# LayerNorm, sparse attention product and block-diagonal product: activations and weights laid out features first, LayerNorm applied behind the products

**Trace summary.** The page is one execution under the profiler, slowest core; times in us unless marked ns, Lnnn a source line. Parts: engine busy times, 40 slices in busy tenths (PEclk is TensorE's granted clock), DMA queues, the critical chain, the costliest instruction groups (busy, mean ns, idle before and its releaser), DMA issues.

```text
span 1358.0 us, 20228 instructions; the slowest of 8 cores (1347.2 to 1358.0 us)
## 1 busy us (share of the span) xinstructions
PE 1269.1 (93%) x7425; PEld 634.7 (47%) x7425; DVE 669.7 (49%) x930; ACT 721.6 (53%) x570; POOL 177.4 (13%) x280
## 2 busy tenths in 40 slices
PE   4787777789999999999999999999999999999998
PEld 2333323334455555555555555555555555555553
DVE  1232111104256655566666566566566555666663
ACT  0000001003367677777677776777776777776771
POOL 4343434444100000000000000000000000000000
PEclk9789988999999999999999999999999999999999
DMA  9999999999935544445444455444455444554410
GB/s 137 147 153 168 171 172 154 172 164 173 151 63 110 114 95 94 96 104 111 110 94 94 97 109 111 104 94 94 101 111 113 96 94 94 106 110 110 95 32 32
DMA packets 87600, 154.45 MB, mean 114 GB/s; under 512 B 7376, under 2 KB 54480, under 8 KB 79568
## 3 DMA queue, kind: packets, MB, share of 16 engines
q0 software_dynamic: 62160, 109.10, 52.3%
q1 hardware_dynamic: 25344, 44.05, 9.5%
HBM read 245.43 MB, written 16.78 MB: 193 GB/s over the span
## 4 chain that ended last, share of the span: by engine, by line
PE 82%; DMA 15%; issue 1%; DVE 1%; POOL 1%; ACT 0%; DVEq 0%; POOLq 0%; ACTq 0%
PE pA L210 33%; PE pA L212 33%; DMA w1b<-w_in 12%; PE pX L145 9%; PE pA L183 8%; DMA pb<-w_in 2%; DMA b2row<-b_in 1%; DVE Ab L302 0%; POOL pb L363 0%; POOL w1b L382 0%; DVE pb L243 0%; DVE fmb L241 0%; POOL pb L372 0%; DVE gs L278 0%; DVE b2B L294 0%
## 5 line engine op out<-in xcount | busy, mean ns | idle before, releaser
L210 PE MATMUL pA<-Ab,xnT 128*128 128x512 bf16 x2048 | 777.2, 379 | 1.8 <-DVE Ab L302 1.8
L212 PE MATMUL pA<-WmT,xnT 128*128 128x512 bf16 x2048 | 777.2, 379 | 0.0
L210 PEld LDWEIGHTS pA<-Ab,xnT 128*128 128x128 bf16 x2048 | 200.6, 98 | 229.6 <-issue 3.4
L212 PEld LDWEIGHTS pA<-WmT,xnT 128*128 128x128 bf16 x2048 | 200.6, 98 | 227.3 <-issue 1.1
L183 PE MATMUL pA<-w2T,w1b 128*128 128x512 bf16 x1024 | 247.7, 400 | 49.1 <-DMA w1b<-w_in 43.5
L252 DVE TENSOR_REDUCE stt<-xb 128x1 f32<-128x4096 bf16 x64 | 282.4, 4412 | 3.3 <-DMA xb<-x_in 3.3
L343 ACT ACTIVATE xn<-xb,stt 128x4096 bf16<-128x4096 bf16 x64 | 243.3, 3802 | 6.0
L332 ACT ACTIVATE xn<-xb 128x4096 bf16<-128x4096 bf16 x64 | 230.6, 3603 | 28.4 <-DMA xb<-x_in 24.2
L228 DVE COPY xnT<-pX 128x1024 bf16<-128x1024 bf16 x256 | 164.9, 686 | 108.8 <-PE pX L145 108.5
L183 PEld LDWEIGHTS pA<-w2T,w1b 128*128 128x128 bf16 x1024 | 101.0, 102 | 192.0 <-issue 95.4
L335 ACT ACTIVATE stt<-stt 128x1 f32<-128x1 f32 x64 | 18.9, 295 | 270.6 <-DVE stt L257 270.6
(11 more groups left out here) (28 smaller groups left out, 275.7 us busy)
## 6 DMA issues: line engine op xcount, KB each, us to landing
xb<-x_in POOLq DMA_DIRECT2D x62, 1024.0 KB, 8.9
w1b<-w_in POOLq DMA_DIRECT2D x160, 192.0 KB, 10.9
xrs<-xres_in SPq DMA_DIRECT2D x64, 256.0 KB, 6.0
out_t<-os SPq DMA_DIRECT2D x64, 256.0 KB, 5.8
smt<-sm_in SPq DMA_DIRECT2D x32, 256.0 KB, 8.5
pb<-w_in POOLq DMA_DIRECT2D x16, 256.0 KB, 15.3
pb<-W_in POOLq DMA_DIRECT2D x16, 256.0 KB, 10.8
fmu<-fm_in SPq DMA_DIRECT2D x16, 128.0 KB, 8.2
```

Source lines behind the costliest of these rows:

```text
L210: t.matmul(pY[:, :], xw, Ab32[:, sc, :], start=(sc == 0), stop=(sc == SC - 1))
L212: i = t.matmul(pF[:, :], xw, WmT32[:, sc, :], start=(sc == 0), stop=(sc == SC - 1))
```

**Old kernel.**

| what | value |
|---|---|
| time, median of 3 runs | 1360.03 us (1357.47 to 1361.92) |
| the profiled execution's own time, span of its slowest core | 1359.55 us, 1358.0 us |
| TensorE (PE) busy | 1269.1 us, 93% of the span |
| VectorE (DVE) busy | 669.7 us, 49% |
| ScalarE (ACT) busy | 721.6 us, 53% |
| GpSimd (POOL) busy | 177.4 us, 13% |
| mean granted TensorE clock of that core | 0.981 of full |
| DMA share, 0 to 300 us / 500 to 1100 us | 0.97 to 1.12 / 0.48 |

**Computes.**

```python
def reference(x, w1, w2, b2, sparse_mask, W, mask):      # x: (2, 4096, 4096) f32
    m = mean(x, -1); v = var(x, -1)
    xn = (x - m) / sqrt(v + 1e-5)
    attn = einsum('ds,td->st', w1, w2) * sparse_mask     # 4096 x 4096
    y = gelu(einsum('bds,st->bdt', xn, attn) + b2)       # exact Gelu
    f = einsum('bsh,oh->bso', xn, W * mask)
    return x + y + f
```

**Modification.** x and the weights are rearranged on the host so that features (the summed index) lie on the partitions: a chunk of x arrives as 128 x 4096 with element `c*128 + k` of partition p holding feature `c*128 + p` of token k. TensorE no longer transposes. The products take the raw x. With r = 1/sd and m the mean of a token, `xn @ Ab` = r (x @ Ab - m colsum(Ab)), and likewise for W, so the column sums of both matrices are made once (accumulated in `acc`, summed over the partitions by a product with ones), and per chunk ScalarE scales them and the bias, GpSimd adds them, Gelu takes r as its scale, and the second product's evacuation multiplies by r. The sums over features are now sums over the 32 blocks in the free dimension (a strided `tensor_reduce` of x and one of its squares, which ScalarE writes in f32), then over the partitions, for four chunks at a time: 32 x 32 transposes and a reduce on VectorE, the sums split into three bf16 parts, and one small product with a permutation matrix. The attention matrix is built in 8 blocks of 512 columns over all eight PSUM banks. The first six chunks' products with `Ab` run ahead of any product with W, then their six products with W run interleaved, while W arrives and is masked; from then on each chunk has its 32 products with `Ab` and then its 32 with W, in seven rotating banks. x has eight buffers.

The core of the diff, added lines alone (`psum` banks are `ps`, W's masked matrix is `WmT`):

```diff
...
+NB = 8
+EARLY = 6
+XS = 8
+NQ = 8
+NGR = RC // 4
+UB = 7
...
+        def xt(j):
+            s = j % XS
+            if s < 2:
+                return xi[:, s * D:(s + 1) * D]
+            if s < 6:
+                return w2T[:, (s - 2) * D:(s - 1) * D]
+            return w1r[:, (s - 6) * D:(s - 5) * D]
...
+            def y_product(i):
+                bank_free(y_unit(i))
+                t.wait_ge(x_ld[i % XS], x_count(i))
+                for c in range(SC):
+                    if i == 0 and c >= 28:
+                        t.wait_ge(a_ev, c + 1)
+                    m = t.matmul(unit_bank(y_unit(i))[:, :], xt(i)[:, c * 128:(c + 1) * 128],
+                                 Ab32[:, c, :], start=(c == 0), stop=(c == SC - 1))
+                m.then_inc(unit_mm, 1)
+            def f_product(i):
+                bank_free(f_unit(i))
+                for c in range(SC):
+                    m = t.matmul(unit_bank(f_unit(i))[:, :], xt(i)[:, c * 128:(c + 1) * 128],
+                                 WmT32[:, c, :], start=(c == 0), stop=(c == SC - 1))
+                m.then_inc(unit_mm, 1)
...
+            t.matmul(ps[7][:, :], ones[:, :], acc[:, :],
+                     start=True, stop=True).then_inc(small_mm, 1)
+            for i in range(1, EARLY):
+                y_product(i)
+            for c in range(SC):
+                if c % 4 == 0:
+                    t.wait_ge(w_mask, c // 4 + 1)
+                for i in range(EARLY):
+                    if c == 0:
+                        bank_free(f_unit(i))
+                    m = t.matmul(unit_bank(f_unit(i))[:, :], xt(i)[:, c * 128:(c + 1) * 128],
+                                 WmT32[:, c, :], start=(c == 0), stop=(c == SC - 1))
+                    if c == SC - 1:
+                        m.then_inc(unit_mm, 1)
+                if c == 24:
+                    group_product(0)
+            for i in range(EARLY, RC):
+                y_product(i)
+                f_product(i)
+                if i == 6:
+                    t.wait_ge(small_ev, 2)
+                    t.wait_ge(accw_op, SC)
+                    t.matmul(ps[7][:, :], ones[:, :], acc[:, :],
+                             start=True, stop=True).then_inc(small_mm, 1)
+                elif i == 7:
+                    group_product(1)
+                elif i % 4 == 0:
+                    group_product(i // 4)
...
+            def a_evacuate(k):
+                v.wait_ge(a_mm, k + 1)
+                v.wait_ge(sm_ld[k % 6], 16 * (k // 6 + 1))
+                v.tensor_tensor(Ab32[:, k, :], ps[(k // 4 % 2) * 4 + k % 4][:, :], auxs(k),
+                                ALU.mult).then_inc(a_ev, 1)
+            def a_accumulate(k):
+                v.wait_ge(a_ev, k + 1)
+                if k == 0:
+                    v.tensor_copy(acc[:, :], Ab32[:, 0, :]).then_inc(acc_op, 1)
+                else:
+                    v.wait_ge(acc_op, k)
+                    v.tensor_tensor(acc[:, :], acc[:, :], Ab32[:, k, :],
+                                    ALU.add).then_inc(acc_op, 1)
+            def mask(q):
+                v.wait_ge(W_ld[q % 3], 16 * (q // 3 + 1))
+                v.wait_ge(fm_ld[q % 3], 16 * (q // 3 + 1))
+                w = WmT[:, q * 2048:(q + 1) * 2048]
+                v.tensor_tensor(w, w, fms[:, (q % 3) * 2048:(q % 3 + 1) * 2048],
+                                ALU.mult).then_inc(w_mask, 1)
+            def sums(src, dst, read):
+                v.tensor_reduce(dst, src.rearrange("p (c k) -> p k c", k=128),
+                                AX.X, ALU.add).then_inc(read, 1)
+            def statistics(j):
+                v.wait_ge(x_ld[j % XS], x_count(j))
+                sums(xt(j), S[:, (j % 4) * 128:(j % 4 + 1) * 128], x_sum)
+                v.wait_ge(x_sq, j + 1)
+                sums(xsq, S[:, 512 + (j % 4) * 128:512 + (j % 4 + 1) * 128], xsq_read)
...
+            def group_first(g):
+                v.wait_ge(x_sum, 4 * g + 4)
+                v.wait_ge(xsq_read, 4 * g + 4)
+                T = part[:, 0:1024]
+                step(v.transpose(T, S[:, :]))
+                after()
+                step(v.tensor_reduce(R[:, :], T.rearrange("p (b k) -> p b k", k=32),
+                                     AX.X, ALU.add))
+                after()
+                R8 = R.ap().rearrange("p (b j) -> p b j", j=4)
+                Rr8 = Rr.ap().rearrange("p (b j) -> p b j", j=4)
+                R38 = R3.ap().rearrange("p (b x j) -> p b x j", x=3, j=4)
+                if g >= 1:
+                    v.wait_ge(small_mm, group_small(g - 1) + 1)
+                step(v.tensor_copy(R38[:, :, 0, :], R8))
+                after()
+                step(v.tensor_tensor(Rr8, R8, R38[:, :, 0, :], ALU.subtract))
+                after()
+                step(v.tensor_copy(R38[:, :, 1, :], Rr8))
+                after()
+                v.tensor_tensor(R38[:, :, 2, :], Rr8, R38[:, :, 1, :],
+                                ALU.subtract).then_inc(r3_set, 1)
+            def group_second(g):
                 if g == 0:
+                    v.wait_ge(c_ld[1], 16)
+                v.wait_ge(small_mm, group_small(g) + 1)
+                v.tensor_tensor(Pd[:, :], ps[7][:, 0:96], diag[:, :],
+                                ALU.mult).then_inc(small_ev, 1)
+                v.wait_ge(small_ev, group_small(g) + 1)
+                if g >= 3:
+                    v.wait_ge(prep_v, 4 * (g - 2))
+                    v.wait_ge(gelu_done, 4 * (g - 2))
+                step(v.tensor_reduce(st(g, TOT, 8), Pd.ap().rearrange("p (b k) -> p b k", k=12),
+                                     AX.X, ALU.add))
+                after()
+                step(v.tensor_scalar(st(g, NEGM), st(g, TOT), -1.0 / D, None, ALU.mult))
+                step(v.tensor_scalar(st(g, EX2E), st(g, TOT + 4), 1.0 / D, EPS,
+                                     ALU.mult, ALU.add))
+                after()
+                step(v.tensor_tensor(st(g, MSQ), st(g, NEGM), st(g, NEGM), ALU.mult))
+                after()
+                v.tensor_tensor(st(g, VAR), st(g, EX2E), st(g, MSQ),
+                                ALU.subtract).then_inc(var_set, 1)
+                v.wait_ge(sd_set, g + 1)
+                step(v.reciprocal(st(g, RSTD), st(g, SD)))
+                after()
+                v.tensor_tensor(st(g, NMR), st(g, NEGM), st(g, RSTD),
+                                ALU.mult).then_inc(st_set, 1)
+            def y_evacuate(i):
+                v.wait_ge(unit_mm, y_unit(i) + 1)
+                v.wait_ge(u_op, 2 * EARLY + i - EARLY + 1)
+                v.tensor_tensor(ybs(i), unit_bank(y_unit(i))[:, :], ybs(i),
+                                ALU.add).then_inc(y_ev, 1)
+            def f_evacuate(i):
+                v.wait_ge(unit_mm, f_unit(i) + 1)
+                v.wait_ge(st_set, i // 4 + 1)
+                if i < EARLY:
+                    v.wait_ge(xr_ld[i % 6], 16)
+                else:
+                    v.wait_ge(pre_op, 2 * (i + 1))
+                v.scalar_tensor_tensor(auxs(i), unit_bank(f_unit(i))[:, :], sti(i, RSTD),
+                                       auxs(i), ALU.mult, ALU.add).then_inc(f_ev, 1)
+            v.memset(ones[:, :], 1.0).then_inc(ones_set, 1)
...
+            for i in range(8, RC):
+                if i + 4 < RC:
+                    statistics(i + 4)
+                    if i % 4 == 3:
+                        group_first(i // 4 + 1)
+                if i % 4 == 0:
+                    group_second(i // 4)
+                y_evacuate(i)
+                f_evacuate(i)
...
+            def square(j):
+                s.wait_ge(x_ld[j % XS], x_count(j))
+                if j == 0:
+                    s.wait_ge(a_mm, 32)
+                else:
+                    s.wait_ge(xsq_read, j)
+                s.activation(xsq, xt(j), AF.Square).then_inc(x_sq, 1)
...
+            def prepare(i):
+                s.wait_ge(st_set, i // 4 + 1)
+                if i == 0:
+                    s.wait_ge(c_ld[0], 16)
+                if i < EARLY:
+                    if i >= 2:
+                        s.wait_ge(u_op, 2 * (i - 1))
+                    s.activation(two(tv, i), csA[:, :], AF.Identity,
+                                 scale=sti(i, NEGM)).then_inc(prep_v, 1)
+                    s.activation(two(tb, i), b2B[:, :], AF.Identity,
+                                 scale=sti(i, SD)).then_inc(prep_b, 1)
+                else:
+                    s.wait_ge(pre_op, 2 * (i - 5))
+                    s.activation(ybs(i), csA[:, :], AF.Identity, scale=sti(i, NEGM))
+                    s.wait_ge(u_op, 2 * EARLY if i < EARLY + 2 else 2 * EARLY + i - EARLY - 1)
+                    s.activation(two(tb, i), b2B[:, :], AF.Identity,
+                                 scale=sti(i, SD)).then_inc(prep_b, 1)
+                    s.wait_ge(pre_op, 2 * (i - 1))
+                    s.activation(two(tv, i), csW[:, :], AF.Identity,
+                                 scale=sti(i, NMR)).then_inc(prep_v, 1)
```

(402 more changed lines are left out.)

347 lines of the change are left out of this document (69 added, 278 removed).

**Estimate beforehand.** TensorE bounds the kernel before; after the change VectorE does, at 14.7 us per chunk. The sum 275 + 20 + 6 x 13.8 + 58 x 14.7 + 10 gives about 1240 us, range 1185 to 1700 us.

**Outcome.** New time over old: 1.2121, so slower.

The kernel after takes 1649.59 us (median of 4 runs, 1648.05 to 1680.91) against 1360.97 us for the kernel before, measured beside it: a ratio of 1.2121, 95% interval 1.2089 to 1.2154. It is slower by a fifth. The run of 1680.91 us is a slow one (cores 0 and 1 took over 1676 us, at a granted clock of 0.83 in place of 0.86), and the ratio is of fast runs alone.

The account below looks back on a forecast made before the run.

Parts of the forecast that it names:

- the price of those sums: On VectorE, per chunk: sums of x and its squares at 4.41 us each if strides cost nothing, 8.8 us together.
- half rate: VectorE's strided reads at half speed: two sums 17.6 us, chunk 23.5 us, kernel about 1700 us; chance of slower 0.40.
- the start of the second stage: First six chunks behind the weights: 6 x 13.8 us by TensorE's products, plus 20 us for masking W and first statistics.
- VectorE would be the limit: Behind the first chunks: VectorE needs 14.7 us per chunk, just above TensorE's 13.8 us.
- The weight stage: Ahead of the first product of x: ends at 275 us, from 221 us of products plus about 50 us for transfers.
- 20 us for masking W and the first statistics: Behind the weights: work hidden before the change now comes after them and adds 20 us.

**Why the prediction was wrong.**

- **The main cause.** The sums for LayerNorm's statistics read elements 256 or 512 bytes apart, and that takes a sum on VectorE from 4.41 to 7.1 us. With as many sums reading neighbours instead (so of other elements than LayerNorm's) and nothing else changed the kernel took 1318.31 us in place of 1649.59 us, 0.9693 of the kernel before. Two sums in each of 64 chunks put 5.4 us on VectorE per chunk, and VectorE sets the pace: between 467 and 1600 us it waits for no product of TensorE.
- **The step that failed** was the price of those sums. The prediction put them at 4.41 us "if strides cost nothing", the duration of the contiguous sum of before, which gave 14.7 us per chunk and 1240 us in all. It named the other case, half rate, with 17.6 us for two sums and about 1700 us; measured were 14.2 us for two sums, a slowdown by 1.6, and 1649.59 us. Neither price had a row, as the kernel before has no read at such a distance; the forecast took the lower one and gave slower a chance of 0.40. That 1649.59 us lies near the 1700 us is partly luck: with its 23.5 us per chunk the prediction's own sum comes to 1751 us, and with the sums as measured (20.1 us per chunk) to 1554 us, mainly because the start of the second stage was sized too low.
- **That VectorE would be the limit was right.** With contiguous sums four chunks take 61.6 us, 15.4 us each, near the 14.7 us forecast; TensorE's products of one chunk need 13.8 us. VectorE waits for no product in that kernel between 490 and 1230 us. So even without the strides most of the 1.8 us per chunk that the transposes had taken is not won: before, chunks followed at 15.60 us.
- **The weight stage was right.** The forecast was 275 us for its end; the first product of x starts at 267.28 us, against 353.81 us before. It had allowed 221 us for products and about 50 us for transfers; up to there TensorE was busy for 229 us and idle for 38 us. The 86.5 us won are more than the whole gain of 42 us that the kernel with contiguous sums has.
- **The start of the second stage was sized too low.** By the prediction's sum, VectorE would take the second product of chunk 8 out of its bank (the chunk's last step there) at 275 + 20 + 83 + 3 x 14.7 = 422 us. It did at 541.65 us, and with contiguous sums at 489.17 us, so 67 us of the excess are not the strides'. The prediction priced the first six chunks by TensorE's products, 13.8 us each, and put 20 us for masking W and the first statistics. But VectorE makes the sums of chunks 0 to 12 ahead of that step, 26 sums of 7.1 us or 185 of the 274 us since the first product of x, and behind chunk 5 it stood 26.8 us for GpSimd, in both kernels.
- **The sum by parts.** To chunk 8: 541.65 - 422 = 120 us above the forecast. Chunks 8 to 56: 1002.4 us, 20.9 us each in place of 14.7 us, 297 us above. The rest: 102.5 us in place of 113 us. That is 407 us, from 1240 us to the span of 1646.6 us. With contiguous sums the same three parts were 489.2, 741.2 and 86.9 us, so the strides cost 52, 261 and 16 us of them; the other 36 us of the middle part are the 0.7 us by which a chunk was priced too low without them.
- **The long wait on TensorE's row is not the cause.** It stood 410.5 us for VectorE ahead of the groups' small products. With those products one chunk later in its order that wait fell to 234.8 us, 122.5 us came up at the banks, the period stayed, and the kernel took 1636.65 us; the 13 us were won behind the last sums, where VectorE does wait for products.

**What to carry to other kernels.**

Moving work off the bounding engine is worth only what the next one has to spare: here VectorE had 14.7 us of forecast work against 13.8 us, so one price on it that had no row decided the sign. An operation whose access pattern is new to the kernel should not be priced by the row of the same operation on neighbours; the distance in bytes belongs to the price. And the engine with the longest wait can be the one that is held up, as TensorE was here: the engine to look at is the one whose own list is full over a period.

**What the runs showed of the hardware.**

A `tensor_reduce` on VectorE over 4096 elements per partition takes 4.41 us at distances up to 8 bytes and 7.0 to 7.65 us at 16 bytes and beyond, for bf16 and f32 alike: the step is sharp, the cost does not double, and it does not grow with the distance. The Trainium skill (Advanced Engine Details and Errata, SBUF Cachelines) says that SBUF has lines of 16 bytes and that at least two hits on one are needed to hide the access. The place of the step agrees, with two elements per line at 8 bytes (4.41 us) and one at 16 bytes (7.45 us in f32, 7.65 us in bf16); the size of the penalty is what these runs add. That the lines are the mechanism was not tested apart from this.

When TensorE starts again after 25.39 us of waiting, its first 32 products take longer than the next, by the timeline of the kernel after:

```profile
930.45 0.24 PE L223 MATMUL ps<-R,perm 128*128 128x96 bf16 x1 [25.39 <-DVE R L358]
930.69 8.85 PE L207 MATMUL ps<-Ab,w2T 128*128 128x512 bf16 x32
939.37 7.07 PE L214 MATMUL ps<-WmT,w2T 128*128 128x512 bf16 x32
```

That is 8.85 us, at a mean granted clock of 0.79 of full, against 7.07 us at 1.00. The mean granted clock of the stretch from 467 to 1600 us is 0.83 of full (full is the upper of its two levels of 1.2 and 2.4 GHz), where before it was 1.00 from 500 to 1100 us, with TensorE busy throughout. It cost nothing in that stretch, as VectorE waited for no product in it.
